# A vision tower's first part: x brought in already transposed, one split pass per view, straight-line engine programs

### Which function is being tuned?

```python
# x: (32, 4, 128, 256) float32; W: (256, 1024)
base, others = x[:, 0], x[:, 1:]
dots = einsum('bsf,bntf->bnst', base, others)
sim = dots / norm(base)[:, None, :, None] / norm(others)[:, :, None, :]
aligned = einsum('bnst,bntf->bnsf', nan_to_num(sim), others)
feats = concatenate([base[:, None], aligned], axis=1)    # then (b, s, n*f)
h = feats @ W.T + b
h = h + attention(layernorm(h))                          # 16 heads, one K and V
h = h + experts(layernorm(h))                            # top 1 of 8, SiLU
```

### What does the change do?

The host hands x in twice, once with the tokens first and once transposed (features on the partitions), and the token weights transposed. TensorE's transposes of x and of the weights are gone; ScalarE and VectorE split x out of the transposed input in SBUF. The similarity and the projection of a view, which lie side by side in one bank, are scaled and split in one pass of 384 columns each on ScalarE and VectorE, both by the norm to the power of -1/2 (so the powers for the other views are -1/4 of the squares' sum). The loops of the engines are written out, the order of the steps is set anew, and the powers of the norms are worked out two batches ahead. The diff, cut:

```diff
+        xT_in = [sb1(f"xT_in{k}", [P, NV, KC, P]) for k in range(2)]
...
-        simT_hi = [sb1(f"simT_hi{k}", [P, NO, P], fp32r) for k in range(2)]
-        simT_lo = [sb1(f"simT_lo{k}", [P, NO, P], fp32r) for k in range(2)]
-        proj_hi = [sb1(f"proj_hi{k}", [P, NO, E], fp32r) for k in range(2)]
-        proj_lo = [sb1(f"proj_lo{k}", [P, NO, E], fp32r) for k in range(2)]
+        inv_norm = [sb1(f"inv_norm{k}", [P, NV]) for k in range(4)]
+        dots_hi = [sb1(f"dots_hi{k}", [P, NO, 3 * P], fp32r) for k in range(2)]
+        dots_lo = [sb1(f"dots_lo{k}", [P, NO, 3 * P], fp32r) for k in range(2)]
...
+        w_in = hb_all[:, B - NV * KC:B, :].rearrange("p (n c) e -> p n c e", n=NV)
...
+        xnT_ps, qkv_ps = bank[0], bank[1]
         base_ps, mix_ps = bank[2], bank[3]
-        xn_ps = wide[:, 3, :]
-        LAG1 = 3
...
+                def load_xT(b):
+                    wait(sp, x_lo_done, b - 1)
+                    sp.dma_start(xT_in[b % 2][:, :, :, :], xT[b]).then_inc(xT_loaded[b % 2], 16)
+
+                def load_x(b):
+                    wait(sp, squares_done, b - 1)
+                    sp.dma_start(xin[b % 2][:, :, :], x[b]).then_inc(x_loaded[b % 2], 16)
+
+                load_xT(0)
+                for n in (1, 2, 3):
+                    sp.dma_start(w_in[:, n, :, :], tok_wT[:, n, :, :]).then_inc(w_loaded[n], 16)
+                load_x(0)
+                sp.dma_start(w_in[:, 0, :, :], tok_wT[:, 0, :, :]).then_inc(w_loaded[0], 16)
+                load_xT(1)
+                load_x(1)
+                sp.dma_start(b1_in[:, :], b1.rearrange("e (c p) -> (e c) p", p=P)).then_inc(b1_loaded, 16)
+                for b in range(2, B + 2):
+                    if b < B:
+                        load_x(b)
+                        load_xT(b)
...
+                gp.memset(norm_power[:, 0:1], -0.5).then_inc(gp_setup, 1)
+                gp.memset(norm_power[:, 1:NV], -0.25).then_inc(gp_setup, 1)
...
+                def inverse_norms(b):
+                    gp.wait_ge(squares_done, b + 1)
+                    wait(gp, h_ready, b - 3)
+                    wait(gp, dots_lo_done, NO * (b - 3))
+                    gp.tensor_scalar_max(norms2[b % 2][:, :], norms2[b % 2][:, :], TINY).then_inc(clamped, 1)
+                    gp.wait_ge(clamped, b + 1)
+                    gp.tensor_tensor(inv_norm[b % 4][:, :], norms2[b % 2][:, :], norm_power[:, :],
+                                     ALU.pow).then_inc(inv_norm_ready, 1)
...
+                def dots(b):
+                    k = b % 2
+                    pe.wait_ge(x_lo_done, b + 1)
+                    for n in range(NO):
+                        if b == 0:
+                            pe.wait_ge(wT_copied, n + 1)
+                        wait(pe, dots_lo_done, NO * (b - 1) + n + 1)
+                        blocks = slice(0, 2 * STRIDE[n] + 1, STRIDE[n])
+                        for c in range(KC):
+                            last = split_products(wide[:, n, 0:3 * P], xT_hi[k][:, n, c, :], xT_lo[k][:, n, c, :],
+                                                  moving_hi[k][:, c, blocks, :], moving_lo[k][:, c, blocks, :],
+                                                  c == 0, c == KC - 1)
+                        last.then_inc(dots_ready, 1)
...
-                        for a in range(E // P):
-                            last = nc.tensor.transpose(wide[:, n, (c * 2 + a) * P:(c * 2 + a + 1) * P],
-                                                       w_in[:, a, n * F + c * P:n * F + (c + 1) * P], ident[:, :])
-                    last.then_inc(wT_ready, 1)
-
-                def step(i, u):
-                    if v := visit(i, u, 0, B):
-                        b, use, k = v
-
-                        pe.wait_ge(x_loaded[k], 16 * use + 16)
-                        for half, ps, ready, copied in ((0, x01_ps, x01_ready, x01_lo_done),
-                                                        (1, x23_ps, x23_ready, x23_lo_done)):
-                            wait(pe, copied, b)
-                            for n in range(2):
-                                for c in range(KC):
-                                    last = nc.tensor.transpose(ps[:, (n * KC + c) * P:(n * KC + c + 1) * P],
-                                                               xin[k][:, 2 * half + n, c * P:(c + 1) * P], ident[:, :])
-                            last.then_inc(ready, 1)
...
+                def mix(b):
+                    k = b % 2
+                    pe.wait_ge(dots_lo_done, NO * b + NO)
+                    wait(pe, h_ready, b)
+                    for n in range(NO):
+                        last = split_products(mix_ps[:, 0:E], dots_hi[k][:, n, 0:P], dots_lo[k][:, n, 0:P],
+                                              dots_hi[k][:, n, P:], dots_lo[k][:, n, P:], n == 0, n == NO - 1)
+                    last.then_inc(mix_ready, 1)
...
+                        xn_transposes(t - 2)
+                    if 0 <= t - 1 < B:
+                        mix(t - 1)
+                    if t < B:
+                        dots(t)
+                        from_base(t)
+                    if 0 <= t - 2:
+                        qkv(t - 2)
                 pe.wait_ge(b1_loaded, 16)
...
+                def x_high(b):
+                    k = b % 2
+                    act.wait_ge(xT_loaded[k], 16 * (b // 2) + 16)
+                    wait(act, base_ready, b - 1)
+                    nc.scalar.copy(moving_hi[k][:, :, 0, :], xT_in[k][:, 0, :, :])
+                    nc.scalar.copy(xT_hi[k][:, :, :, :], xT_in[k][:, 1:NV, :, :]).then_inc(x_hi_done, 1)
...
-                def step(i, u):
-                    if v := visit(i, u, 0, B):
-                        b, use, k = v
-
-                        wait(act, x01_ready, b + 1)
-                        wait(act, base_ready, b - 1)
-                        nc.scalar.copy(moving_hi[k][:, :, 0, :],
-                                       x01_ps[:, 0:KC * P].rearrange("p (c s) -> p c s", c=KC))
-                        nc.scalar.copy(xT_hi[k][:, 0, :, :],
-                                       x01_ps[:, KC * P:2 * KC * P].rearrange("p (c s) -> p c s", c=KC)).then_inc(x01_hi_done, 1)
-                        wait(act, x23_ready, b + 1)
-                        nc.scalar.copy(xT_hi[k][:, 1:3, :, :],
-                                       x23_ps[:, :].rearrange("p (n c s) -> p n c s", n=2, c=KC)).then_inc(x23_hi_done, 1)
...
+                def dots_high(b, n):
+                    k = b % 2
+                    if n == 0:
+                        act.wait_ge(inv_norm_ready, b + 1)
                         wait(act, mix_ready, b - 1)
-                        for n in range(NO):
-                            wait(act, dots_ready, NO * b + n + 1)
-                            nc.scalar.activation(simT_hi[k][:, n, :], wide[:, n, 0:P], ACT.Copy,
-                                                 scale=inv_norm[k][:, n + 1:n + 2])
-                            nc.scalar.copy(proj_hi[k][:, n, :], wide[:, n, P:3 * P]).then_inc(dots_hi_done, 1)
...
+                for t in range(B + 2):
+                    if 0 <= t - 2:
+                        xnT_high(t - 2)
+                    for n in range(NO):
+                        if t < B:
+                            dots_high(t, n)
+                        if t + 2 < B:
+                            squares(t + 2, n)
+                    if t + 2 < B:
+                        squares(t + 2, NO)
+                        x_high(t + 2)
...
+                def x_low(b):
+                    k = b % 2
+                    dve.wait_ge(x_hi_done, b + 1)
+                    low_part(moving_lo[k][:, :, 0, :], xT_in[k][:, 0, :, :], moving_hi[k][:, :, 0, :])
+                    low_part(xT_lo[k][:, :, :, :], xT_in[k][:, 1:NV, :, :], xT_hi[k][:, :, :, :]).then_inc(x_lo_done, 1)
...
-                        wait(dve, x01_hi_done, b + 1)
-                        wait(dve, base_ready, b - 1)
-                        low_part(moving_lo[k][:, :, 0, :], x01_ps[:, 0:KC * P].rearrange("p (c s) -> p c s", c=KC),
-                                 moving_hi[k][:, :, 0, :])
-                        low_part(xT_lo[k][:, 0, :, :], x01_ps[:, KC * P:2 * KC * P].rearrange("p (c s) -> p c s", c=KC),
-                                 xT_hi[k][:, 0, :, :]).then_inc(x01_lo_done, 1)
-                        wait(dve, x23_hi_done, b + 1)
-                        low_part(xT_lo[k][:, 1:3, :, :], x23_ps[:, :].rearrange("p (n c s) -> p n c s", n=2, c=KC),
-                                 xT_hi[k][:, 1:3, :, :]).then_inc(x23_lo_done, 1)
...
+                def dots_low(b, n):
+                    k = b % 2
+                    dve.wait_ge(dots_hi_done, NO * b + n + 1)
+                    if n == 0:
                         wait(dve, mix_ready, b - 1)
+                    nc.vector.scalar_tensor_tensor(out=dots_lo[k][:, n, :], in0=wide[:, n, 0:3 * P],
```

(268 more changed lines are left out.)

88 lines of the change are left out of this document (6 added, 82 removed).

### Where does the old version spend its time?

The page is one execution under the profiler, slowest core; times in us unless marked ns, Lnnn a source line. Parts: engine busy times, 40 slices in busy tenths (PEclk is TensorE's granted clock), DMA queues, the critical chain, the costliest instruction groups (busy, mean ns, idle before and its releaser), DMA issues. The chain is left out here.

```text
span 833.4 us, 20739 instructions
## 1 busy us (share of the span) xinstructions
PE 742.6 (89%) x5903; PEld 667.9 (80%) x5903; DVE 618.9 (74%) x1345; ACT 540.1 (65%) x1190; POOL 478.4 (57%) x855
## 2 busy tenths in 40 slices
PE   4999999999968999999999723999979997999796
PEld 4999999999955666777677423999879997998796
DVE  3777777777746888888888385788758875887584
ACT  4777776666643666777776321887757784877482
POOL 3455555555542555555555346567667767776663
PEclk9999999999976999999999955999989998999898
DMA  6222222222000111111111143666656575667420
GB/s 161 90 77 76 76 77 83 81 80 81 25 1 2 41 41 40 45 40 39 39 39 46 45 168 132 207 231 225 204 186 196 205 230 197 218 223 250 134 71 0
DMA packets 70639, 91.74 MB, mean 110 GB/s; under 512 B 9009, under 2 KB 61488, under 8 KB 70608
## 3 DMA queue, kind: packets, MB, share of 16 engines
q1 hardware_dynamic: 62816, 77.77, 28.6%
q0 software_dynamic: 6976, 13.30, 5.0%
q10 hardware_dynamic: 816, 0.30, 0.1%
HBM read 82.15 MB, written 14.42 MB: 116 GB/s over the span
## 5 line engine op out<-in xcount | busy, mean ns | idle before, releaser
L151 DVE TENSOR_TENSOR w_lo<-w_in,w_hi 128x512 fp32r<-128x512 f32 x138 | 118.8, 864 | 0.0
L1138 ACT ACTIVATE hidden<-wide,b_cols 128x256 f32<-128x256 f32 x184 | 77.3, 472 | 53.4 <-PE wide L157 53.4
L155 PE MATMUL bank<-w_hi,hidden_hi 128*128 128x256 f32 x368 | 108.8, 296 | 0.0
L156 PE MATMUL bank<-w_lo,hidden_hi 128*128 128x256 f32 x368 | 106.7, 290 | 0.0
L157 PE MATMUL bank<-w_hi,hidden_lo 128*128 128x256 f32 x368 | 106.7, 290 | 0.0
L155 PE MATMUL wide<-slotT_hi,w_hi 128*128 128x256 f32 x368 | 105.1, 286 | 1.4 <-DVE slotT_lo L151 1.4
L156 PE MATMUL wide<-slotT_lo,w_hi 128*128 128x256 f32 x368 | 104.7, 285 | 0.0
L157 PE MATMUL wide<-slotT_hi,w_lo 128*128 128x256 f32 x368 | 104.7, 284 | 0.0
L807 DVE TENSOR_REDUCE neg_max<-wide 128x8 f32<-128x1024 f32 x64 | 78.1, 1223 | 10.2 <-PE wide L644 10.2
L1041 POOL DMA_INDIRECT out<-finished,scatter_ids x46 | 57.2, 1243 | 49.0 <-POOL scatter_ids L1038 34.2
L1018 POOL DMA_INDIRECT normed<-normed_rows,gather_ids x46 | 61.9, 1345 | 38.2 <-POOL gather_ids L1029 38.2
(11 more groups left out here) (207 smaller groups left out, 2254.1 us busy)
## 6 DMA issues: line engine op xcount, KB each, us to landing
w_in<-in_L_ffn_W SPq DMA_DIRECT2D x46, 1024.0 KB, 5.6
xin<-in_x SPq DMA_DIRECT2D x32, 512.0 KB, 3.5
residual_rows<-row SPq DMA_DIRECT2D x32, 128.0 KB, 1.7
normed_rows<-row SPq DMA_DIRECT2D x32, 128.0 KB, 1.7
b_rows<-in_L_ffn_b SPq DMA_DIRECT2D x23, 128.0 KB
w_in<-in_L_tok_W SPq DMA_DIRECT2D x4, 256.0 KB, 4.7
qT<-max_T SPq DMA_DIRECT2D x64, 4.0 KB, 1.7
normed<-normed_rows,gather_ids POOLq DMA_INDIRECT x46, 4.4
```

What stands on the lines that cost most here:

```text
L151: return nc.vector.tensor_tensor(dst, src, hi_part.bitcast(fp32), ALU.subtract)
L155: nc.tensor.matmul(acc, a_hi, b_hi, start=first, stop=False)
L156: nc.tensor.matmul(acc, a_hi, b_lo, start=False, stop=False)
L1138: last = nc.scalar.activation(hidden[:, c, :], wide[:, p, (c % 2) * SLOT_TOKENS:(c % 2 + 1) * SLOT_TOKENS], ACT.Silu, bias=b1_cols[k][:, c ...
```

### How long did it take before?

| | |
|---|---|
| time, median of 3 runs (lowest to highest) | 832.47 us (829.52 to 833.45) |
| span of the profiled execution | 833.4 us |
| TensorE busy over the span | 742.6 us (89%) |
| VectorE busy | 618.9 us (74%) |
| ScalarE busy | 540.1 us (65%) |
| GpSimd busy | 478.4 us (57%) |
| mean granted TensorE clock | 0.943 of full speed |
| bytes moved by DMA | 91.74 MB |

### Faster or slower?

Faster: a run takes 2.4% less time than it did.

The changed kernel takes 811.97 us (median of 4 runs, 810.99 to 812.60); the kernel before, timed beside it, 831.59 us (829.52 to 833.45). The ratio is 0.9755, 95% interval 0.9727 to 0.9783: 19.6 us less. The profiled execution took 812.11 us, its span is 809.9 us.

What follows compares the result with a forecast made beforehand. The prediction took TensorE to bound the first part, about 230 us. From 832.5 us it took 25 for the transposes and 2 for the start, added 1 for waits, making 806; it predicted 807 us, 798 to 821.

Steps and rivals of the forecast that it cites:

- The eight transposes, 0.79 us a batch and 25 us in all: First part, TensorE: x's transposes go with nothing in their place; a batch falls from 6.8 to 6.0 us, 25 us less.
- VectorE and the others fit into 6.0 us: First part: the other engines keep within the new batch time, VectorE at 4.8 to 5.2 us a batch.
- 1 us given back over the part: First part: in-order waits, with VectorE close to 6.0 us, cost 1 us of the gain.
- the low parts of x: First part, VectorE: now read from SBUF, they stay near 1.4 us a batch.
- the scaled low parts: First part, VectorE: three passes of 384 elements, some 550 ns each, replace three pairs of 348 and 415 ns.
- The start, 2 us less: Kernel start: weight transposes and waits for weights go, but transposed x must land and be split first; 2 us less.
- The way to a slower kernel, 838 us: First part: slow low parts and VectorE's waits set a 6.9 us period, TensorE's clock drops; 838 us, slower given 0.05.
- the rate of the expert weights: Slower case, first part: x's low parts from SBUF run at 864 ns for 512 elements, 1.73 us a batch.

### Why was the prediction right, and where it was off?

The main cause of the measured outcome: TensorE was the bound of the first part, and the eight transposes of a batch's x went from it. With eight such transposes put back alone, and all else of the change kept, the kernel took 832.47 us, as the kernel before (ratio 0.9982, 0.9956 to 1.0008). With the transposed x alone in the kernel before, its loops, order and two passes kept, it took 812.68 us, against 811.97 for the whole change. The prediction of 807 us, 798 to 821, holds 811.97, for the reason that it gave; two smaller terms of its sum were off, both to the same side.

**The eight transposes, 0.79 us a batch and 25 us in all.** Right, and a little small. Without any wait of TensorE a step takes 5.91 us (seen with two bias additions of VectorE moved, below), and with the eight put back 6.79 us: 0.87 us before rounding, 26 us over 30 steps. The 0.79 us from start to start left out that in the kernel before the first matmul behind the eight takes 0.20 us to the next start, where later ones take 0.12.

**VectorE and the others fit into 6.0 us, with 1 us given back over the part.** The sums were right, the 1 us was not: it was taken without a row behind it, and 7 us came. VectorE was forecast at 4.8 to 5.2 us a batch, and 32.47 of 40 us are 5.0 us of a step of 6.16; the low parts of x cost 1.38 us, as predicted (1.4), and the scaled low parts took 609 ns each where 550 were forecast. But what ends last is a chain through three engines: VectorE waits 1.1 us a step for ScalarE's high part of the next x, and only then adds two biases and makes the residual; GpSimd norms it, and TensorE needs the normed rows. Every other step came out 0.4 us long, and the mean step was 6.16 in place of 5.91 us. With the two bias additions moved ahead of the split of x, and no work taken away, all steps from the third batch on took 5.91 us, the last batch's dots started 6.9 us earlier, and the kernel took 806.98 us. The prediction had the sum of busy times; it should have followed the in-order wait to its consumer, which the diff shows: VectorE's new order puts the split ahead of the biases, and the split waits for ScalarE's last work of the step.

**The start, 2 us less.** Wrong: nothing was gained there. The first dots begin 9.3 us earlier (9.22 against 18.56 us), but the second batch's begin at 26.17 against 26.15 us. TensorE waits 3.35 us for the base's weights and, before it can mix, 4.02 us for the low parts of the first dots:

```profile
18.41 0.58 PE L140 MATMUL bank<-w0T_hi,moving_hi 128*128 128x256 f32 x1 [3.35 <-DVE w0T_lo L136]
...
24.09 0.58 PE L140 MATMUL bank<-dots_hi 128*128 128x256 f32 x1 [4.02 <-DVE dots_lo L458]
```
```profile
14.66 0.42 ACT L368 ACTIVATE square<-xin 128x256 f32<-128x256 f32 x1 [4.45 <-DMA xin<-in_x]
...
17.01 0.62 ACT L356 CAST w0T_hi<-hb_all 128x512 fp32r<-128x512 f32 x1 [0.65 <-DMA hb_all<-in_tok_wT]
...
21.09 0.56 ACT L385 ACTIVATE dots_hi<-wide,inv_norm 128x384 fp32r<-128x384 f32 x1
```

These are rows of TensorE and of ScalarE in the kernel after. ScalarE waits for x of the first batch, then for the weights of the base, and in its order also splits the attention weights and the second batch's x, and squares that x, before it comes to the first dots at 21.09. The DMA share of 10 to 20 us is 0.89; before it was 0.44:

```profile
10.00:20.00 10.00, 5.54 (x24) 4.76 (x23) 4.37 (x10) 5.48 (x19) 1.29 (x2) 1.00 0.44 138
```

That the loads and this order are what holds the start was read from the trace and not tried by an edit.

**The rivals.** The way to a slower kernel, 838 us, had VectorE as the bound. That the low parts from SBUF would run at the rate of the expert weights did not come: they took 951 ns for 768 elements, where the weights took 864 for 512. Nor did more waiting make VectorE the bound: it stood idle 1.2 us of a step of 6.16 us, against 1.4 of 6.80 before. What the change had besides is small: with two passes per view again the last batch's dots started 3.6 us later (and the kernel took 819.76 us, of which about 4 us lie after the first part and stay open), and the kernel before with the transposed x alone, its loops kept, had the same period of 6.16 us.

The sum of what was measured: 30 x 0.87 = 26 us for the transposes, less 30 x 0.25 = 7.5 us for the wait, is 18.6 us; 0.7 us are lost by the third batch, and 17.9 us were read at the last one. The remaining 1.7 us of the 19.6 are less than what the rest of the kernel varies by: from the last batch's dots to the end, six profiled executions, of the two kernels and of four variants of them, took 598.3 to 603.9 us.

The Trainium skill, on the page "Perfetto Trace Analysis", section "Optimization Strategy", says to find the gaps on the engine that one optimizes and follow the awaited semaphore to the instruction that sets it. This trace agrees: the gap of 0.34 us that TensorE had ahead of the transposes of the normed rows led, through GpSimd and VectorE, to the order of VectorE that gave 5 us.

### What carries over to other kernels?

Work taken from the bounding engine pays in full only until the next chain closes: after working out the new period, follow each in-order wait of the helpers to what the bounding engine needs from it, not only their busy sums. Where a helper waits for another engine, put work whose inputs are ready into that wait; here it cost two moved statements. And undo the one part that you hold to be the cause before you credit the rest of a large rewrite: here the rest, taken together, measured nothing beyond it. The new order left TensorE waiting as long (6.16 us a step against 5.91 without a wait) as the old one (6.14).

### What did the runs show that was not expected?

A matmul row that reads busy all the time is not at its peak. From 60 to 180 us TensorE read as busy for 120.00 us both in the kernel before with the transposed x alone, which had 803 matmuls there, and in the changed kernel with the two bias additions moved, which had 836 of the same kinds; only the weight loads told them apart, 116.83 us against 120.00. The Trainium skill, on its page "Trainium Kernel Development and Optimization", section "Performance Expectations", calls matmul busy time a bad measure of how close a kernel is to its roofline, as matmuls are pipelined, and the busy share of the weight loads a good one. These runs agree.

The granted clock fell in the start of the kernel after, and in these rows not in the kernel before (the last one):

```profile
18.00:27.00 9.00, 4.57 (x18) 4.27 (x19) 5.83 (x11) 7.07 (x24) 1.28 (x2) 0.50 0.80 285
27.00:33.00 6.00, 5.60 (x35) 5.37 (x34) 3.02 (x7) 4.49 (x14) 3.59 (x7) 0.89 0.27 94
...
18.00:27.00 9.00, 9.00 (x51) 8.91 (x50) 5.33 (x14) 7.18 (x30) 2.58 (x4) 1.00 0.38 117
```

The granted clock from 18 to 27 us is 0.50, that is 1.2 of 2.4 GHz, after TensorE had done almost nothing from 15 to 18 us (0.06 us busy); matmuls of 256 columns started 0.21 us apart, and 0.12 once the clock was back. But a granted clock of 1.00 in a row does not show the pace either: in the kernel before, the first dots also came at the slow pace, 0.32 us apart, and 0.17 later,

```profile
19.35 0.52 PE L157 MATMUL wide<-moving_hi,xT_lo 128*128 128x384 f32 x1
19.67 0.52 PE L155 MATMUL wide<-moving_hi,xT_hi 128*128 128x384 f32 x1
...
22.51 0.33 PE L156 MATMUL wide<-moving_lo,xT_hi 128*128 128x384 f32 x1
22.68 0.33 PE L157 MATMUL wide<-moving_hi,xT_lo 128*128 128x384 f32 x1
```

and so did those of the kernel after until 14.48 us, under a granted clock of 1.00. Why the row does not show it stays open. An early first product bought nothing because what came behind it waited. The slow pace hardly adds to that: by these distances it cost the kernel after an estimated 1.9 us (nine matmuls of the first mix, 2.08 us where the next mix took 1.18, and seven dots, 2.18 where seven took 1.2), and the kernel before 1.7 us (eleven dots in 3.60 us where eleven took 1.9).
